# Attention block on eight cores: the order of the first loads and splits, of two maxima, and of the last weights

### Which function is being tuned?

```python
def _L0_conv_ref(x, w_qkv, b_qkv, w_proj, b_proj):
    B, C, H, W = x.shape                      # 16, 512, 32, 32
    S = H * W
    d_k = C // N_HEADS                        # 64
    scale = d_k ** (-0.5)
    xr = x.reshape(B, C, S).transpose(0, 2, 1)
    qkv = (xr @ w_qkv + b_qkv).reshape(B, S, N_HEADS, 3 * d_k)
    q, k, v = jnp.split(qkv, 3, axis=-1)
    attn = jnp.einsum('bihd,bjhd->bijh', q, k) * scale
    attn = jax.nn.softmax(attn, axis=2)
    out = jnp.einsum('bijh,bjhd->bihd', attn, v).reshape(B, S, N_HEADS * d_k)
    out = out @ w_proj + b_proj
    out = out.transpose(0, 2, 1).reshape(B, C, H, W)
    return out + x
```

### Which lines change?

Four things are reordered; no arithmetic is added.

1. Loads and splits: the first block of x is loaded ahead of any weights, and the first weights come in three parts (channel tile 0, tile 1, tiles 2 and 3) instead of two halves. ScalarE, VectorE and TensorE follow that order; at channel tile 0 TensorE does both heads for one half of the columns before the other half.
2. ScalarE splits the value weights of the second pair of heads ahead of the first two evictions instead of behind them.
3. VectorE takes the maxima 4 and 5 earlier against low parts of head 1 and of the values, the fourth low part of the values goes into unit 0, and the fourth value projection is cut in two around a pass of scores.
4. W_LAST moves from units 4 and 6 to 12 and 20, W_LATE from 5 and 9 to 10 and 12. The store that waits for both low parts of W_LATE stays at unit 11 of the queue.

```diff
--- before.py
+++ after.py
@@ -68,9 +68,9 @@
     OUT_STORE = {unit + span: 8 + i for unit, (i, span) in LAST_OUT.items()}
     PAIRS = HEADS // 2
     HALF_K = KT // 2
-    W_LATE = {5: 2, 9: 3}
+    W_LATE = {10: 3, 12: 2}
     W_STORE = {2: 1, 4: 2, 20: 0}
-    W_LAST = {4: slice(0, HALF_K), 6: slice(HALF_K, KT)}
+    W_LAST = {12: slice(0, HALF_K), 20: slice(HALF_K, KT)}
     WP_LOAD = {15: 0, 19: 1, 23: 2, 31: 3}
     WP_SPLIT = {30 + k: k for k in range(KT)}
 
...
@@ -297,7 +298,8 @@
             return v_split[j][:, 0], v_split[j][:, 1], w_raw[j][:, :, :, 2 * D:3 * D]
 
         ALL_K = slice(0, KT)
-        K_HALVES = [slice(i * HALF_K, (i + 1) * HALF_K) for i in range(2)]
+        K_PARTS = [slice(0, 1), slice(1, HALF_K), slice(HALF_K, KT)]
+        K_OF = [range(ks.start, ks.stop) for ks in K_PARTS]
 
         def v_place(i):
             half, pair = i // 4 % 2, i % 4
@@ -356,12 +358,11 @@
                 sp.dma_start(w_stage[j][:, ks], w_qkv[rows, heads].rearrange("(k p) c -> p k c", p=P)
                              ).then_inc(loaded, 16)
 
-            def load_x_first(k):
-                for c in (k, k + KT):
-                    sp.dma_start(x_stage[c], x_chunk(0, c)).then_inc(x_staged[c], 16)
+            def load_x_first(c):
+                sp.dma_start(x_stage[c], x_chunk(0, c)).then_inc(x_staged[c], 16)
 
             def store_wqk(j):
-                sp.wait_ge(wqk_low[j], 2 if j in (0, 3) else 1)
+                sp.wait_ge(wqk_low[j], {0: 3, 3: 2}.get(j, 1))
                 sp.dma_start(wq_d[2 * j:2 * j + 2].rearrange("h p s k c -> p h (s k c)"),
                              qk_flat[j].rearrange("p (h r) -> p h r", h=2).bitcast(f32)).then_inc(wqk_stored[j], 16)
 
@@ -377,10 +378,16 @@
             sp.sem_inc(st_free, 1)
 
 
-            for ks, loaded in zip(K_HALVES, (w_begun, w_loaded[0])):
-                load_w(0, ks, loaded)
-                for k in range(ks.start, ks.stop):
-                    load_x_first(k)
+            load_x_first(0)
+            load_w(0, K_PARTS[0], w_begun[0])
+            load_x_first(KT)
+            load_w(0, K_PARTS[1], w_begun[1])
+            load_x_first(1)
+            load_x_first(1 + KT)
+            load_w(0, K_PARTS[2], w_loaded[0])
+            for k in K_OF[2]:
+                load_x_first(k)
+                load_x_first(k + KT)
             bq = b_qkv.rearrange("(h c) -> c h", c=3 * D)
             sp.dma_start(bqk[:, 0:2], bq[0:P, 0:2], allow_slow_non_contiguous=True).then_inc(bqk_loaded, 16)
             for j in (1, 2):
@@ -605,18 +612,20 @@
                     for e in range(k * NT // KT, (k + 1) * NT // KT):
                         _, i, j = TERMS[e]
                         if i:
-                            pe.wait_ge(wqk_low[0], k // HALF_K + 1)
+                            pe.wait_ge(wqk_low[0], min(k, HALF_K) + 1)
                         elif j and k == KT - 1 and n == 1:
                             pe.wait_ge(x_low_end, 1)
                         elif j:
                             pe.wait_ge(x_low_first[n], k + 1)
                         else:
-                            pe.wait_ge(wqk_high[0], k // HALF_K + 1)
+                            pe.wait_ge(wqk_high[0], min(k, HALF_K) + 1)
                             pe.wait_ge(x_high, NH * k + n + 1)
                         mm = project_qk(qk_banks[n], 0, 0, n, (e,))
                     if k == KT - 1:
                         mm.then_inc(qk_done, 1)
-                for n in range(NH):
+                    if k == 0:
+                        project_qk(qk_banks[2 + n], 0, 1, n, range(NT // KT))
+                for n in range(NH) if k > 0 else ():
                     mm = project_qk(qk_banks[2 + n], 0, 1, n, range(k * NT // KT, (k + 1) * NT // KT))
                     if k == KT - 1:
                         mm.then_inc(qk_done, 1)
@@ -641,9 +650,10 @@
             pe.wait_ge(max_done, EARLY)
             first_scores(0, EARLY, s1).then_inc(s1_done, 1)
             pe.wait_ge(vl_done, 2)
-            first_v(3)
+            project_v(v_banks[3], 0, 3, wv, range(NT))
             pe.wait_ge(max_done, EARLY + 1)
             first_scores(0, EARLY + 1, s1).then_inc(s1_done, 1)
+            project_v(v_banks[3], 0, 3, wv, range(NT, 2 * NT)).then_inc(v_done, 1)
 
             pe.wait_ge(l_done, QK0)
             pe.wait_ge(ready, 1)
@@ -821,20 +831,26 @@
                 nc.scalar.activation(high, raw, ACT.Copy).then_inc(wv_high[j], 1)
 
 
-            for ks, loaded in zip(K_HALVES, (w_begun, w_loaded[0])):
+            act.wait_ge(x_staged[0], 16)
+            split_x(0, 0, x_stage[0])
+            act.wait_ge(w_begun[0], 16)
+            w_high_qk(0, K_PARTS[0])
+            act.wait_ge(x_staged[KT], 16)
+            split_x(0, KT, x_stage[KT])
+            for i, loaded in ((1, w_begun[1]), (2, w_loaded[0])):
                 act.wait_ge(loaded, 16)
-                w_high_qk(0, ks)
-                for k in range(ks.start, ks.stop):
+                w_high_qk(0, K_PARTS[i])
+                for k in K_OF[i]:
                     for c in (k, k + KT):
                         act.wait_ge(x_staged[c], 16)
                         split_x(0, c, x_stage[c])
             w_high_v(0)
+            act.wait_ge(w_loaded[1], 16)
+            w_high_v(1)
             act.wait_ge(bqk_loaded, 16)
             for n in range(NH):
                 act.wait_ge(qk_done, n + 1)
                 qk_high(0, n, qk_banks[n])
-            act.wait_ge(w_loaded[1], 16)
-            w_high_v(1)
             w_high_qk(1, ALL_K)
             act.wait_ge(w_loaded[2], 16)
             w_high_qk(2, ALL_K)
@@ -850,7 +866,7 @@
                 act.wait_ge(v_done, i + 1)
                 v_high(i, v_banks[i])
 
-            act.wait_ge(wqk_low[0], 2)
+            act.wait_ge(wqk_low[0], 3)
             act.wait_ge(wv_low[0], 1)
 
             def body(B):
@@ -991,14 +1007,22 @@
 
 
             nc.vector.memset(ones[:].bitcast(f32), 1.0).then_inc(ones_set, 1)
-            for i, ks in enumerate(K_HALVES):
-                high, low, raw = qk_part(0, ks)
+            def w_low_first(i):
+                high, low, raw = qk_part(0, K_PARTS[i])
                 dve.wait_ge(wqk_high[0], i + 1)
                 nc.vector.tensor_tensor(low, raw, high.bitcast(f32), ALU.subtract).then_inc(wqk_low[0], 1)
-                for k in range(ks.start, ks.stop):
-                    dve.wait_ge(x_high, 2 * k + 1)
-                    nc.vector.tensor_tensor(xs[1][:, k, cols(0)], x_stage[k], xs[0][:, k, cols(0)].bitcast(f32),
-                                            ALU.subtract).then_inc(x_low_first[0], 1)
+
+            def x_low_begun(k):
+                dve.wait_ge(x_high, 2 * k + 1)
+                nc.vector.tensor_tensor(xs[1][:, k, cols(0)], x_stage[k], xs[0][:, k, cols(0)].bitcast(f32),
+                                        ALU.subtract).then_inc(x_low_first[0], 1)
+
+            x_low_begun(0)
+            w_low_first(0)
+            for i in (1, 2):
+                w_low_first(i)
+                for k in K_OF[i]:
+                    x_low_begun(k)
             k = KT - 1
             dve.wait_ge(x_high, 2 * k + 2)
             nc.vector.tensor_tensor(xs[1][:, k, cols(1)], x_stage[k + KT], xs[0][:, k, cols(1)].bitcast(f32),
@@ -1021,18 +1045,15 @@
                 maximum(it, s1_banks[it % 2])
             dve.wait_ge(vh_done, 2)
             v_low(1, v_banks[1])
+            dve.wait_ge(s1_done, EARLY + 1)
+            maximum(EARLY, s1[:])
             for n in range(NH):
                 dve.wait_ge(h_done, n + 3)
                 qk_low(1, n, qk_banks[n + 2])
+            dve.wait_ge(s1_done, EARLY + 2)
+            maximum(EARLY + 1, s1[:])
             dve.wait_ge(vh_done, 3)
             v_low(2, v_banks[2])
-            dve.wait_ge(s1_done, EARLY + 1)
-            maximum(EARLY, s1[:])
-            dve.wait_ge(s1_done, EARLY + 2)
-            maximum(EARLY + 1, s1[:])
-            dve.wait_ge(vh_done, 4)
-            v_low(3, v_banks[3])
-            dve.wait_ge(vl_done, V0)
 
             def body(B):
                 b, at = B.b, B.at
@@ -1054,6 +1075,10 @@
                         maximum(it, s1[:])
                     if U % 4 != 0 and B.on(unit := U - 1, UNITS):
                         add_probs(B, unit, 1)
+                    if U == 0 and B.first:
+                        dve.wait_ge(vh_done, V0)
+                        v_low(3, v_banks[3])
+                        dve.wait_ge(vl_done, V0)
 
                     if U in W_LATE and B.first:
                         w_low_v(W_LATE[U])
@@ -1145,7 +1170,7 @@
 
             nc.gpsimd.memset(q2[0:D, :].bitcast(f32), 0.0)
             for i in range(2):
-                nc.gpsimd.memset(k2[i][0:D, :].bitcast(f32), 0.0)
+                nc.gpsimd.memset(k2[i][0:D, :].bitcast(f32), 0.0).then_inc(zeroed, 1)
             for k in range(KT - 1):
                 pool.wait_ge(x_high, 2 * k + 2)
```

(6 more changed lines are left out.)

### What does the profiler show before the change?

How to read it: one execution, slowest core, us unless ns; L and a number is a source line. 1 busy time by engine, 2 the same in 40 slices (tenths; PEclk the granted TensorE clock), 3 DMA queues, 4 the chain that set the end, 5 groups by cost and what they waited for, 6 DMA issues and landing times.

```text
span 506.9 us, 7693 instructions; the slowest of 8 cores (503.6 to 506.9 us)
## 1 busy us (share of the span) xinstructions
PE 495.7 (98%) x2334; PEld 403.2 (80%) x2334; DVE 433.3 (85%) x581; ACT 373.5 (74%) x702; POOL 370.8 (73%) x294
## 2 busy tenths in 40 slices
PE   7998999999999999999999999999999999999996
PEld 5786768888888777888888888889888888777785
DVE  2568998989899999999889978889988998999865
ACT  4536977788788889877878667777777878888830
POOL 4537886879767998888677776777666886799851
PEclk9999999999999999999999999999999999999999
DMA  8458362636472474606155461625225261742225
GB/s 223 149 135 200 116 187 36 147 114 147 145 167 55 125 157 118 129 15 129 51 125 158 126 150 37 147 74 125 64 63 99 80 142 39 155 114 63 60 57 167
DMA packets 49559, 58.19 MB, mean 115 GB/s; under 512 B 29007, under 2 KB 31311, under 8 KB 49262
## 3 DMA queue, kind: packets, MB, share of 16 engines
q1 hardware_dynamic: 49518, 57.70, 46.1%
HBM read 23.01 MB, written 9.56 MB: 64 GB/s over the span
## 4 chain that ended last, share of the span: by engine, by line
PE 90%; POOL 3%; DVE 2%; issue 2%; ACT 1%; DMA 1%; SPq 0%; DVEq 0%; ACTq 0%
PE ps_g L530 19%; PE ps_o L584 11%; PE s L564 11%; PE ps_o L586 11%; PE st_all L669 10%; PE st_all L671 10%; PE ps_g L547 7%; PE st_all L530 2%; POOL p_hl L1173 2%; PE st_all L570 2%; PE st_all L571 1%; PE ps_o L530 1%; DVE acc L964 1%; PE s L530 1%; PE ps_o L547 1%
## 5 line engine op out<-in xcount | busy, mean ns | idle before, releaser
L1173 POOL TENSOR_TENSOR p_hl<-p,p_hl 128x512 fp32r<-128x512 f32 x256 | 326.1, 1296 | 105.4 <-ACT p_hl L872 105.4
L869 ACT ACTIVATE p<-st_all 128x512 f32<-128x512 f32 x256 | 154.2, 602 | 80.8 <-PE st_all L671 68.3
L967 DVE TENSOR_REDUCE nm<-s 128x1 fp32r<-128x1024 f32 x126 | 153.5, 1218 | 27.7 <-PE s L564 27.4
L964 DVE TENSOR_TENSOR acc<-acc,p 128x512 f32<-128x512 f32 x224 | 155.1, 692 | 8.8 <-ACT p_hl L872 1.9
L872 ACT ACTIVATE p_hl<-st_all 128x512 fp32r<-128x512 f32 x256 | 154.9, 605 | 0.0
L584 PE MATMUL ps_o<-p_hl,v_hl 128*128 128x512 f32 x256 | 100.7, 393 | 0.4 <-POOL p_hl L1173 0.4
L669 PE MATMUL st_all<-q,k 128*128 128x512 f32 x256 | 100.0, 390 | 0.7 <-issue 0.7
L586 PE MATMUL ps_o<-p_hl,v_hl 128*128 128x512 f32 x256 | 100.1, 391 | 0.0
L671 PE MATMUL st_all<-q,k 128*128 128x512 f32 x256 | 100.0, 390 | 0.0
L564 PE MATMUL s<-k,q 128*128 128x512 f32 x248 | 77.8, 395 | 1.1 <-DVE nm L967 0.8
L584 PEld LDWEIGHTS ps_o<-p_hl,v_hl 128*128 128x128 f32 x256 | 48.1, 188 | 16.2 <-issue 3.8
(11 more groups left out here) (168 smaller groups left out, 657.8 us busy)
## 6 DMA issues: line engine op xcount, KB each, us to landing
k<-qk_h SPq DMA_DIRECT2D x32, 256.0 KB, 4.2
wq_pair<-wq_d SPq DMA_DIRECT2D x10, 512.0 KB, 5.3
ring_all<-x_in SPq DMA_DIRECT2D x16, 256.0 KB, 4.4
q<-qk_h SPq DMA_DIRECT2D x16, 256.0 KB, 3.8
q<-qk_l SPq DMA_DIRECT2D x16, 256.0 KB, 4.9
k<-qk_l SPq DMA_DIRECT2D x16, 256.0 KB, 5.1
q<-q SPq DMA_DIRECT2D x31, 128.0 KB, 5.1
rinv<-rinv_d SPq DMA_DIRECT2D x31, 128.0 KB, 3.0
```

What stands on the lines that cost most here:

```text
L869: nc.scalar.activation(p[:, to, :], st[slot % RING][:], ACT.Exp, scale=SCALE)
L964: nc.vector.tensor_tensor(acc[:], acc[:], probs, ALU.add).then_inc(acc_done, 1)
L967: nc.vector.tensor_reduce(nm[:, it:it + 1], bank, AXX, ALU.max, negate=True).then_inc(max_done, 1)
L1173: nc.gpsimd.tensor_tensor(p_l[:, to, :], p[:, to, :], p_h[:, to, :].bitcast(f32), ALU.subtract).then_inc(pl_done, 1)
```

### How fast was the old version?

| what | value |
| --- | --- |
| time before, median of 3 (lowest to highest) | 526.8 us (525.61 to 574.39) |
| the profiled execution's own time | 508.89 us |
| its span on the slowest core (all cores) | 506.9 us (503.6 to 506.9) |
| busy share PE / PEld / DVE / ACT / POOL | 98 / 80 / 85 / 74 / 73% |
| chain that ended last | PE 90%, POOL 3%, DVE 2%, issue 2%, ACT 1%, DMA 1% |
| PE busy from 70 to 80 us, and from 80 to 90 us | 10.00 us each |

### What was predicted before the run?

TensorE, busy 98% of the span, was taken as the bound, so only its own waits could be won back. Gains of 1.3 + 0.7 + 0.4 + 0.1 + 0.5 = 3.0 us took 526.8 to 523.8 us, range 503 to 528.

### Faster or slower?

Run time went up by 1.2%.

The kernel is slower. Two executions took 515.75 and 516.38 us, against 509.57 to 510.1 us for four of the kernel before on the same chip; the ratio is 1.0125, with a 95% interval of 1.0105 to 1.0145. Five more executions of the kernel after (525.18 to 573.56 us) and the three times in the table ahead are left out of the ratio, since in some executions, whatever the kernel, some of the cores run at a lower granted clock and the time is some per cent longer; the profiled execution of the kernel after is one of these, with cores 0 and 1 at 0.81 for the first 160 us, so it is read here on its cores 2 to 7, and core 6 stands beside core 6 of before.

A forecast was written before the change was run, and what follows sets the result against it.

The forecast's parts named there:

- What TensorE gains at the head should pass to the end: Head and first twenty units: TensorE's gain there reaches the end, since later it runs without idle time for long stretches.
- Units 12 and 20 receive the late splits: The weight splits taken out of units 4 to 9 go where some slack exists; no cost was priced.
- strongest way to a slower end: Second pair's weights land late for ScalarE and unit 11's store holds back transfers: gains and about 2 us lost, 529 us.
- The early split of the second pair's value weights costs nothing and wins 0.7 us: Before the values' projection: the split ending at 23.08 us on GpSimd, done before the evictions, costs nothing and wins 0.7 us.
- Earlier maxima take back 0.4 us: At the first scores: earlier maxima take back half of the 0.8 us waited for them, 0.4 us.
- The head, 1.3 us: First projection: with x loaded first and a smaller weight part next, it starts near 6.4 instead of 7.75 us, 1.3 earlier.
- Units 4 to 9, 0.5 us: Between 62 and 70 us: weight splits taken out of these units return most of TensorE's 0.6 us idle time, 0.5 us.

### Why was the prediction wrong?

The prediction gave 3.0 us faster; the kernel became 6 us, 1.25%, slower. The main cause is a transfer queue in program order that now waits for later work: the store of the value weights that are split late stayed at unit 11 of the queue (a unit is one of the 64 steps of an image), while one of the low parts it stores moved to unit 12. The queue stands still 7.3 us, the keys of head 3 leave late, and TensorE waits 1.2 to 2.6 us for them at unit 18; on one of the six cores read the granted clock drops to 0.50 with that pause. Moving the late weights alone, with nothing else changed, made the kernel 0.70% slower (0.45 to 0.96%); moving the store behind them took the loss of the whole change from 1.25% to 0.63%. The second cause is of about the same size: GpSimd's work was moved to the time of two VectorE copies that TensorE waits for. With the store moved, making GpSimd wait for the copies took the remaining 0.63% (0.30 to 0.97%) to -0.02% (-0.20 to 0.15%).

Step by step:

- **What TensorE gains at the head should pass to the end.** This step failed first. TensorE is without idle time for long stretches, but that does not mean that its feeds have slack. At unit 18 the keys landed 0.06 to 1.4 us before TensorE came for them in the kernel before. After the change their moves were issued 1.5 us later relative to TensorE's work, and took 1.4 us longer from the first issue to the last landing (9.8 us instead of 8.4, means over cores); what exceeded the slack became a wait.
- **Units 12 and 20 receive the late splits "where some slack exists".** Slack was sought on the engines, not in the order of the queue. The prediction did name the store at unit 11 as its strongest way to a slower end, together with weights that reach ScalarE late, but priced the two at all gains and 2 us more. On a typical core the wait was of that size. The price missed what half a clock adds on one core: with a pause of 2.62 us, units 18 and 19 took 13.04 us instead of 7.27, so that 13.04 - 7.27 - 2.62 = 3.2 us came from the clock alone. The metric is the slowest core. The other half of that risk came true in part: with the store moved, the second pair's weights held back ScalarE's first eviction by 0.7 to 1.1 us on three cores of eight, in the kernel after on one, by 0.45 us.
- **The early split of the second pair's value weights costs nothing and wins 0.7 us.** It took away the 0.7 us that TensorE had waited for GpSimd, but it let GpSimd start its memsets almost 4 us earlier (on core 6 at 19.17 us instead of 23.00), beside VectorE's two copies of head 0. These took 0.42 us each before; after the change the second took 1.14 us on five cores of eight and on one 5.74, until GpSimd's row of instructions was through, and TensorE waited 0.2 to 0.9 us, on that core 6.6, for it. The early split alone, on the old order of loads, changed nothing (0.9995, 0.9984 to 1.0007), since there, on five cores of eight, GpSimd's memsets are over or all but over when the copies begin: it is mostly the two parts together that meet. The Trainium skill (SBUF — State Buffer, Who interferes with whom) says that GpSimd shares a pair of ports with VectorE, that a copy which takes both ports and a GpSimd instruction exclude each other, and that the one that comes second blocks until the first is done. The trace agrees that the copy blocks, and its 5.74 us lasted through several GpSimd instructions, not one.
- **Earlier maxima take back 0.4 us.** They did, on the wait that the prediction looked at: the first scores waited 0.2 us for maxima instead of 0.8. But the maxima went ahead of the low parts of head 1, whose moves then left later, and units 2 and 3 took 8.71 us instead of 7.43. With the low parts first again they took 7.33, while TensorE waited 0.6 to 1.15 us for maxima ahead of unit 0; so the order is worth less than units 2 and 3 show.
- **The head, 1.3 us.** The sign was right, the size too high: the first projection started 0.8 us earlier in the mean of six cores, and unit 0, where this and the early split should have brought 2.0 us, 0.7. The paces that the forecast used, 0.43 us a matmul at first and 0.23 later, are right, though the piece of the chain given for the first shows 1.86 us for three.
- **Units 4 to 9, 0.5 us.** The size was right, the cause was not, so that was luck: units 8 to 11 took 13.49 us instead of 14.07, while VectorE was as busy from 62 to 70 us as before (7.69 of 8 us, before 7.79). With the low parts on VectorE back in units 5 and 9 the same units still took 13.49 us. The move of the query and key weights on ScalarE and GpSimd, which stayed, is what is left as the cause; it was not run by itself, but TensorE's wait there for GpSimd fell from 0.34 to 0.37 us to 0.17.

There is a gain in the change: with three steps undone (late low parts back, GpSimd behind the copies, low parts ahead of the maximum) the kernel took 506.8 to 507.7 us, 0.43% (0.27 to 0.60%) under before, 2.2 us. It is not the sum that was forecast: in that profile unit 0 starts 0.6 us earlier and units 8 to 11 are 0.6 us shorter, 1.3 us up to unit 16 with units 2 and 3. Where the rest of the 2.2 us lies is open.

Open is also why the moves take longer to arrive. From the first issue to the last landing they took 8.4 to 8.6 us in the mean of the cores in the three kernels whose store had landed over 10 us ahead of them, and 9.3 to 10.1 in the five whose store landed 1.4 to 6.6 us ahead; no run puts the store early without its low parts, so that the late store slows the moves is likely and not shown. And how the cores at a lower mean clock divide between the wait at unit 18 and the meeting of the copies with GpSimd was not measured in the kernel after.

### What carries over to other kernels?

When work moves to a later place, look up every instruction of an in-order queue that waits for it, and move those too: a blocked queue delays all that stands behind it, however idle the engines are. Work that an off-path engine starts earlier needs the same question, what else now runs beside it. And where the metric is the slowest of eight cores, price a wait by its longest case and by what the clock does after it, not by its mean.

### What did the runs show of the hardware?

- A VectorE copy of 64x512 that takes 0.42 us took 5.74 and 5.75 us on two cores, in two kernels, while GpSimd ran memsets and subtractions back to back; on most cores it got in between two of them and took 1.14 us.
- A pause of TensorE of 2.62 us at unit 18 came with a granted clock of 0.50 that lasted some 6 us beyond it. The length of the pause alone does not tell whether the clock falls: with the late weights alone, pauses of 1.8, 2.0 and 3.4 us were followed by some 3 us at 0.50, and pauses of 2.6 and 3.0 us on other cores of the same execution were not; in the kernel after, five of 1.2 to 2.0 us were not.
